# Opening of a routed feed-forward stage: order of the first weight copies, one PSUM bank, when expert numbers are loaded, and when the Silu table is loaded

### What does this kernel compute?

```python
x = x + tanh(g_xattn[0]) * L0_xattn(layernorm(x), ctx)
x = x + tanh(g_ffn[0])   * L0_ffn(layernorm(x))
x = x + tanh(g_xattn[1]) * L1_xattn(layernorm(x), ctx)   # its keys and values need only ctx
x = x + tanh(g_ffn[1])   * L1_ffn(layernorm(x))

def L0_ffn(x):
    route = sigmoid(x @ router_w); max_ind = argmax(route, 1); max_prob = max(route, 1)
    for e in range(8):
        h = silu(x @ gate_w[e]) * (x @ up_w[e])
        out = out + where(max_ind == e, h @ down_w[e], 0.0)
    return out * max_prob
```

### What does the change do?

Five edits. On ScalarE the copy of part 3's gate weights and the turned tokens come ahead of the other expert numbers, each of which is now loaded just before its use. On VectorE the copies of parts 1 and 2's gate and part 1's up weights come ahead of all evacuations of keys and values. The fourth keys and values (index 3) get bank 4, in place of bank 1, so the projections 0 to 3 no longer wait for an evacuation. Bank 4 is where the first hidden rows are turned, so that step waits for the first four evacuations, and the wait at the end of the first slot goes. After the router's Exp, ScalarE applies Silu to one column.

```diff
             def keys_values(i):
                 b = KEYS[i]
-                after(pe, s.kv_free, 2 * i - 4 if i < MOST else 0)
+                after(pe, s.kv_free, 2 * i - 4 if CTX <= i < MOST else 0)
...
                     keys_values(4)
+                    pe.wait_ge(s.kv_free, 2 * CTX)
                     turn_hidden(0)
                     keys_values(5)
                     columns(1, 1)
                     down(0, 0)
-
-                    pe.wait_ge(s.kv_free, 8)
                     return
...
             nc.scalar.activation(rexp[:, :, :].rearrange("p b e -> p (b e)"), PS[:, 2, 0:B * E0], ACT.Exp, scale=-1.0).then_inc(s.ex_done, 1)
+            nc.scalar.activation(warm[:, 2:3], mhalf[:, 2:3], ACT.Silu)
...
             act.wait_ge(s.experts_done, 1)
             act.wait_ge(s.w_in, 16 * E0)
-            es = [part_expert(act, 0, q) for q in (3, 2)]
+            e3 = part_expert(act, 0, 3)
+            part_copy(nc.scalar, e3, 0, 3, s.gate3_copied)
+            e2 = part_expert(act, 0, 2)
+            columns(0, 0)
+            part_copy(nc.scalar, e3, 1, 3, s.up_copied)
+            part_copy(nc.scalar, e2, 1, 2, s.up_copied)
             es1 = [part_expert(act, 1, q) for q in range(1, PARTS)]
-            part_copy(nc.scalar, es[0], 0, 3, s.gate3_copied)
-            columns(0, 0)
-            part_copy(nc.scalar, es[0], 1, 3, s.up_copied)
-            part_copy(nc.scalar, es[1], 1, 2, s.up_copied)
             slots(act, tile)
...
         def kv_bank(i):
-            return PS[:, (1, 7, 3)[i % 3] if i < MOST else 4 + i - MOST, :]
+            return PS[:, (1, 7, 3, 4, 7, 3)[i] if i < MOST else 4 + i - MOST, :]
...
             es0 = [part_expert(dve, 0, q) for q in (1, 2)]
-            keys_values(0, 1, False)
             dve.wait_ge(s.w_in, 16 * E0)
             for q, e in enumerate(es0):
                 part_copy(v, e, 0, q + 1, s.gate_copied)
             part_copy(v, es0[0], 1, 1, s.up_copied)
-            keys_values(1, 4, False)
+            keys_values(0, CTX, False)
             slots(dve, tile)
```

### Where does the old version spend its time?

One profiled execution on the slowest core, in us unless ns is written; L12 is line 12 of the kernel. 1 busy time (PEld: TensorE's weight loads), 2 busy tenths in 40 slices (PEclk: granted clock), 3 DMA queues, 4 the chain that ended last, 5 costly groups with the idle time before them and its releaser, 6 DMA issues.

```text
span 726.0 us, 14583 instructions
## 1 busy us (share of the span) xinstructions
PE 704.4 (97%) x4990; PEld 567.3 (78%) x4991; DVE 441.4 (61%) x788; ACT 364.5 (50%) x819; POOL 300.2 (41%) x443
## 2 busy tenths in 40 slices
PE   8999899999899999999999999999999999999997
PEld 6888643445677788998899988888788888888886
DVE  6888578545988654554444554445656666666565
ACT  4888346775677644455445455445433232323233
POOL 3242366785887484221322212220333443444340
PEclk9999999999999999999999999999999999999999
DMA  8980121103100010101011010100033343333421
GB/s 280 420 355 1 29 73 41 43 31 103 30 16 24 3 37 22 37 23 37 22 58 36 22 36 22 65 1 23 23 107 105 119 120 111 101 122 110 123 79 59
DMA packets 22669, 55.63 MB, mean 77 GB/s; under 512 B 3408, under 2 KB 11216, under 8 KB 21600
## 3 DMA queue, kind: packets, MB, share of 16 engines
q1 hardware_dynamic: 21856, 52.93, 22.0%
q0 software_dynamic: 768, 2.10, 0.9%
HBM read 50.23 MB, written 4.78 MB: 76 GB/s over the span
## 4 chain that ended last, share of the span: by engine, by line
PE 83%; ACT 6%; POOL 4%; DVE 4%; issue 2%; DMA 1%; ACTq 1%; SPq 0%; DVEq 0%; POOLq 0%
PE PS L357 17%; PE PS L359 17%; PE PS L358 17%; PE PS L1915 7%; PE PS L1538 5%; PE PS L1563 2%; PE PS L475 2%; PE PS L481 2%; PE PS L521 2%; PE PS L1921 2%; PE PS L512 2%; PE PS L534 2%; POOL Z L859 1%; ACT x_probT L688 1%; PE PS L463 1%
## 5 line engine op out<-in xcount | busy, mean ns | idle before, releaser
L1301 ACT ACTIVATE hhh<-hh 128x512 fp32r<-128x512 f32 x50 | 31.6, 632 | 103.7 <-DVE hh L1323 94.7
L357 PE MATMUL PS<-tTh,wh 128*128 128x512 f32 x200 | 78.3, 391 | 0.8 <-DVE tTl L678 0.5
L359 PE MATMUL PS<-tTh,wl 128*128 128x512 f32 x200 | 77.9, 389 | 0.0
L358 PE MATMUL PS<-tTl,wh 128*128 128x512 f32 x200 | 77.9, 389 | 0.0
L678 DVE TENSOR_TENSOR hhl<-hh,hhh 128x512 fp32r<-128x512 f32 x50 | 52.4, 1047 | 35.4 <-ACT hhh L1301 35.4
L2126 POOL CAST ah<-araw 128x512 fp32r<-128x512 f32 (+1 forms) x32 | 16.2, 507 | 134.5 <-PE PS L359 134.5
L1389 POOL CAST wh<-wraw 128x512 fp32r<-128x512 f32 (+1 forms) x50 | 26.2, 523 | 108.5 <-PE PS L359 108.5
L2024 ACT ACTIVATE sm<-sm,nmx 128x128 f32<-128x128 f32 x128 | 49.7, 391 | 37.8 <-DVE nmx L2087 37.8
L678 DVE TENSOR_TENSOR oTl<-PS,oTh 128x512 fp32r<-128x512 f32 x32 | 22.1, 691 | 71.6 <-ACT oTh L2018 71.6
L1391 POOL TENSOR_TENSOR wl<-wraw,wh 128x512 fp32r<-128x512 f32 (+1 forms) x50 | 58.0, 1161 | 8.4 <-POOL wh L1389 8.0
L1319 DVE TENSOR_TENSOR act_s<-act_s,PS 128x512 f32<-128x512 f32 x44 | 30.2, 687 | 38.4 <-PE PS L359 38.4
(11 more groups left out here) (288 smaller groups left out, 1995.2 us busy)
## 6 DMA issues: line engine op xcount, KB each, us to landing
WE<-moe SPq DMA_DIRECT2D x8, 1536.0 KB, 18.3
wraw<-moe SPq DMA_DIRECT2D x25, 384.0 KB, 3.0
araw<-attn SPq DMA_DIRECT2D x16, 384.0 KB
cwb<-cw_d SPq DMA_DIRECT2D x20, 256.0 KB, 3.8
WX<-wx SPq DMA_DIRECT2D x4, 512.0 KB, 7.0
avraw<-attn_v SPq DMA_DIRECT2D x8, 256.0 KB
cwb<-cw_d SPq DMA_DIRECT2D x4, 448.0 KB, 3.5
cwb<-cw_d SPq DMA_DIRECT2D x4, 384.0 KB, 3.4
```

What stands on the lines that cost most here:

```text
L357: nc.tensor.matmul(out, wh_, xh_, start=first, stop=False, **kw)
L358: nc.tensor.matmul(out, wh_, xl_, start=False, stop=False, **kw)
L359: return nc.tensor.matmul(out, wl_, xh_, start=False, stop=last, **kw)
L1301: nc.scalar.activation(hhh[half][:, :], hh[half][:, :], ACT.Copy).then_inc(s.hi_done, 1)
```

### How fast was the old version?

| | |
|---|---|
| time, median of 3 (lowest to highest) | 728.47 us (726.83 to 728.71) |
| span of the profiled execution | 726.0 us |
| busy: TensorE matmul / VectorE / ScalarE / GpSimd | 704.4 / 441.4 / 364.5 / 300.2 us |
| TensorE's share of the chain that ended last | 83% |
| mean granted TensorE clock | 0.998 |

### Faster or slower?

New time over old: 1.0035, so close to no change.

The changed kernel takes 731.32 us, median of 22 runs (726.53 to 733.27), against 728.47 us before, also of 22 runs (726.83 to 729.88): a ratio of 1.0035 with a 95% interval of 1.0025 to 1.0045. The two medians themselves lie 2.85 us apart (1.0039). The profiled execution spans 729.8 us (before: 726.0), and TensorE is busy 704.5 us (before: 704.4). From 86.0 to 93.7 us TensorE was granted 0.78 of its clock there and was busy 7.32 us, against 1.00 and 6.15 us in the changed kernel; nothing waited for that, as the token positions came at the same time (93.69 and 93.68 us).

What follows compares the result with a forecast made beforehand. TensorE was taken to bound the kernel (704.4 us busy of 726.0). The earlier gains were cut to 0.4 to 0.7 us by slot 1's tokens: 728.47 - 0.5 = 728.0 us, range 726.5 to 729.2; 0.87 for within 0.3%.

Steps and rivals of the forecast that it cites:

- The expert numbers loaded one by one make the tokens and gate early, by about 0.4 us: ScalarE, slot 0: with one load ahead of its first weight copy, tokens ready near 99.5 us; gate and up gain about 0.4.
- The table load taken out of the way makes Silu 1.5 to 2 us earlier, and the turn of the hidden rows, right behind the fifth keys, 1.2 us earlier: Table loaded in ScalarE's idle time: Silu, before at 105.72 us, 1.5 to 2 earlier; TensorE's hidden-row turn about 1.2 earlier.
- The evacuations that VectorE now does later still end before the hidden product, so the new wait ahead of the turn adds nothing: VectorE, ahead of TensorE's hidden-row turn: the later evacuations still end before the product, so the new wait costs nothing.
- The change leaves the eight scatters where they are: Ahead of slot 1's token load, issued at 107.01 us: the eight scatters stay put; tokens land at 109.0 to 109.3.
- 0.4 to 0.7 us remain, set by the landing of slot 1's tokens: TensorE's turn of slot 1's tokens, before at 109.71 us: their landing leaves 0.4 to 0.7 us, carried to the end.
- The strongest way to a slower end is VectorE's copies holding GpSimd up: VectorE's weight copies amid the scatters delay slot 1's load about 1.4 us and its turn 1 us, giving 729.5 us.
- The range of 726.5 to 729.2 us is as wide as the three timed executions before lay apart: Whole kernel: range around the forecast 728.0 us, its width taken from the spread of three earlier timed executions.

### Why the prediction of a slight gain was wrong

The main cause: VectorE's mean square of the fourth keys (the keys that TensorE projects fourth for layer 1) took 0.41 us when undisturbed and 3.95 us in the changed kernel, because it met GpSimd's first three weight copies, which stand back to back. Behind it in VectorE's program comes the product that makes the hidden rows of the first slot, for which TensorE waited. That product started at 108.36 us, 0.04 us after the mean square ended, in place of 106.75, though Silu had started 3.21 us earlier than before. With GpSimd's copies held back until those rows were written the mean square took 0.41 us and the kernel 728.03 us, against 731.32 changed and 728.47 before. With VectorE's old order put back alone, the first keys and values handled ahead of VectorE's weight copies, it took 728.65 us.

The Trainium skill says in "SBUF — State Buffer", section "Who interferes with whom", that a VectorE instruction with two SBUF inputs contends with a GpSimd instruction that reads SBUF. The traces agree: the mean square reads the keys twice from SBUF and took 3.95 us beside the copies; the product of the hidden rows, with one operand in PSUM, took its usual 0.69 us amid them. By the Trainium skill, "SBUF — State Buffer", section "Summary: rules for kernel authors", the second of the two to issue is blocked until the first has finished. The measurement differs: by the recorded starts the mean square came 0.66 us ahead of the first copy, and yet it was held for three copies in a row and ended 0.29 us after the last.

The prediction's steps, one by one:

- *The expert numbers loaded one by one make the tokens and gate early, by about 0.4 us.* Right, and undersized: gate started at 100.52 us in place of 101.39, 0.87 us earlier, as the fourth keys, with a bank of their own, also ran 0.26 us earlier and 0.1 us shorter.
- *The table load taken out of the way makes Silu 1.5 to 2 us earlier, and the turn of the hidden rows, right behind the fifth keys, 1.2 us earlier.* Silu came 3.21 us earlier, so that part was right and undersized. The turn came 1.69 us later (109.19 for 107.50). With VectorE's old order put back it came 1.18 us earlier, counted from VectorE's cast of the token positions. The size of 1.2 us was in part luck: 0.4 us of gate and up and the 0.37 us that TensorE had waited for the product make only 0.8.
- *The evacuations that VectorE now does later still end before the hidden product, so the new wait ahead of the turn adds nothing.* This is the step that failed. The wait itself did add nothing: it counts the eight bias additions of the first four keys and values, and the last of them ended at 104.45 us, 4.7 us ahead of the turn. But the fourth mean square stands between these additions and the product, and the step allowed it nothing for a meeting with GpSimd's copies; it took 3.95 us in place of 0.41, and the product started 1.61 us later than before. The trace before held a warning: a VectorE copy of 0.68 us had taken 1.76 us beside the same GpSimd copies, off the path.
- *The change leaves the eight scatters where they are.* This failed with it. The fourth mean square started 0.21 us later (104.37 for 104.16), and the last scatter, with the copies behind it, 0.53 us earlier (104.06 for 104.59), so that the two met. The scatters lost less time: in the kernel before, two that began just inside a mean square took 1.32 and 1.16 us, and in the changed kernel none behind the first took more than 1.01. That the mean squares lengthened those two is read from the traces and wasn't tried by itself.
- *0.4 to 0.7 us remain, set by the landing of slot 1's tokens.* Right up to the turn of those tokens, and not behind it. With VectorE's old order put back, so without the collision, TensorE did wait for them, and turned them 0.66 us earlier than before (15.36 us after the cast in place of 16.02). But it then stood idle 0.45 us before down, which started only 0.08 us earlier (16.25 for 16.33), and the stage was 0.03 us shorter than before (74.77 against 74.80 us from the cast to the last slot's rows).
- *The strongest way to a slower end is VectorE's copies holding GpSimd up.* The two engines did collide, in the other direction: GpSimd held VectorE up, the scatters came earlier, and slot 1's load was issued 0.54 us earlier, not 1.4 us later.
- *The range of 726.5 to 729.2 us is as wide as the three timed executions before lay apart.* It is 2.7 us wide, and they lay 1.88 us apart (726.83 to 728.71).

What no step had is the second half of the loss. TensorE idled 3.1 us ahead of the turn, and its clock was granted at 0.52 in the 3.3 us behind, nearly all of that at 1.2 GHz; TensorE's next projection, the sixth keys, took 3.28 us for 1.88. With matmuls of zeros put into the idle stretch, and the mean square still at 3.96 us, the clock stayed at 1.00 and the kernel took 729.64 us, so 1.68 us less by the medians. In the profiled stages the loss of 3.56 us divides into 1.67 for the clock and 1.89 for the late hidden rows.

Not settled: why the mean square lost to copies whose recorded start lies 0.66 us after its own. The traces fit a rule in which copies already queued behind the last scatter count, and later ones don't. The mean square was long where it started 0.31 us into that scatter (the changed kernel) and 0.30 us (with the matmuls of zeros) and the copies were ready. It was short at 0.29 us with the copies held back, and at 0.75 us where only VectorE's order was changed and the first copy came later. That is read from the traces and wasn't tried by itself. Three of the 22 runs of the changed kernel, at 726.5 to 728.0 us, may have missed the collision; none of them was traced.

### What carries over to other kernels?

Before work is moved on one of VectorE and GpSimd, set the new times of both side by side, and look for instructions with both operands in SBUF on one and copies in a row on the other; price the meeting by the length of the whole row of copies, not of one. A trace can show such a meeting already, off the path and so without cost, as here, and a move can bring it onto the path. A wait that opens on TensorE costs more than its length if the clock falls behind it, so read the granted clock in the stretch after each wait.

### What did the hardware show that was not expected?

- A VectorE instruction can be passed by several GpSimd instructions in a row: a mean square took 3.95 us for 0.41 against three copies of about 1.0 us each. Where GpSimd's copies were held until the hidden rows were written, and stood further apart, the next mean square met them and took 1.13 us.
- Harm or none was a matter of tenths of a microsecond: a mean square that ended 0.02 us before the last scatter started (104.57 and 104.59 us in the kernel before) lost nothing.
- With VectorE's old order put back, TensorE waited for the load of slot 1's tokens at their turn, and needed another 0.45 us before the next matmul. Between the two its program loads an expert number into a register; that this is the 0.45 us wasn't tried. In the kernel before, where the tokens had landed in time, down followed the turn at once (110.02 us, the turn ending at 110.09).
